# Graph attention with eight cores: masks made in pairs, more groups turned by exclusive or, other order at the start

### What does this kernel compute?

```
ht = (h @ W).reshape(n_nodes, 4, 32).transpose(1, 0, 2)
src = einsum('hnd,hd->hn', ht, a[:, :32, 0]);  tgt = einsum('hnd,hd->hn', ht, a[:, 32:, 0])
e = src[:, :, None] + tgt[:, None, :]
e = where(e >= 0, e, 0.01 * e);  e = where(adj > 0, e, -9e15)
h_prime = einsum('hnm,hmd->hnd', softmax(e, axis=-1), ht)
out = layernorm(x + h_prime.transpose(1, 0, 2).reshape(n_nodes, 128))
```

### What does the change do?

K of neighbouring groups is made by one instruction for 13 pairs, over a common buffer of 16 slots (the node features now lie in its second half); K has 16 slots instead of 8. Exclusive-or groups: 7 (25 to 31) instead of 4. Added groups: 6 instead of 5. The features of heads 2 and 3 are split in runs of 16 tiles (head 2 had runs of 8). At the start the own scores (`fill_srow(0)`) are made ahead of the projection, two compares of head 0 go from after the projection to between its fills on ScalarE, the sums over x move later, and 8 instead of 15 dummy products stand behind the first small product.

```diff
-    CSLOTS, KSLOTS, JSLOTS, VSLOTS = 16, 8, 2, 3
+    CSLOTS, KSLOTS, JSLOTS, VSLOTS = 16, 16, 2, 3
...
-    run_tiles = [(h, first, end) for first, end in ((0, 4), (4, 8), (8, 16), (16, 24), (24, 32)) for h in range(2)]
-    run_tiles += [(2, n * 8, n * 8 + 8) for n in range(4)] + [(3, 0, 16), (3, 16, 32)]
+    CONVERTED = tuple((k, k + 1) for k in range(G))
+    RUN_CUTS = (0, 4, 8, 16, 24, 32)
+    run_tiles = [(h, first, end) for first, end in zip(RUN_CUTS, RUN_CUTS[1:]) for h in range(2)]
+    run_tiles += [(h, first, first + 16) for h in range(2, H) for first in (0, 16)]
...
-    XOR_GROUPS = (13, 28, 30, 31)
-    ADDED_GROUPS = {9: 13, 11: 15, 16: 20, 18: 22, 24: 28}
-    BESIDES = {0: "ssssc", 1: "scsss", 2: "ss", 3: "sss", 4: "ss", 5: "scs", 6: "ccs", 7: "ss", 9: "cs", 10: "ss",
-               11: "s", 12: "sss", 13: "cs", 14: "sss", 15: "srr", 17: "sr", 18: "s", 19: "s", 20: "srss", 21: "ssm",
-               22: "d", 23: "sas", 24: "si", 25: "r", 26: "s", 27: "qsr", 28: "y", 29: "mdai"}
-    BY_VECTOR = tuple(place_of[0, n // GT] * GT + n % GT for n in range(20))
-    BEFORE_TMAX, BEFORE_TCOL, BEFORE_TDIFF = 17, 19, 20
+    PAIRS = (2, 4, 6, 8, 10, 14, 16, 18, 20, 22, 24, 26, 28)
+    UNITS = [(g, g + 1) if g in PAIRS else (g,) for g in range(ALLG) if g - 1 not in PAIRS]
+    XOR_GROUPS = (25, 26, 27, 28, 29, 30, 31)
+    ADDED_GROUPS = {11: 15, 16: 20, 18: 23, 20: 23, 22: 25, 24: 29}
+    last_of = [max([place_of[h, G - 1]] + [at for g, at in ADDED_GROUPS.items() if GROUPS[g][0] == h]) for h in range(H)]
+    BESIDES = {0: 'scscsss', 1: 'sss', 2: 'sscscss', 4: 'ssscs', 6: 'sscs', 8: 'ssscsss', 10: 'ss', 12: 's', 13: 'ss', 14: 'ssrr',
+               16: 'srr', 18: 'md', 20: 'asisq', 22: 'sys', 24: 's', 26: 'r', 28: 'rmdai', 30: 'q'}
+    BEHIND_MASKS = "y"
+    HEAD_0_AHEAD, ACT_AHEAD_AFTER = 22, (1, 5)
+    BY_VECTOR = tuple(place_of[0, n // GT] * GT + n % GT for n in (0, *range(1 + len(ACT_AHEAD_AFTER), HEAD_0_AHEAD)))
+    BEFORE_TMAX, BEFORE_TCOL, BEFORE_TDIFF = 18, 19, 20
...
-    SUM_AFTER = {3: 2, 6: 3, FILLS - 1: 4}
+    SUM_AFTER = {3: 2, FILLS - 1: 3}
+    LAST_SUM_AT = 3
     TOTAL_AT = 4
-    WARM, HOLE, IDLE = 29, 6, 6
-    ROW_AFTER = 1
...
+                if p in ACT_AHEAD_AFTER:
+                    compare(own_tiles.pop(0))
                 if p in SUM_AFTER:
                     sum_nodes(SUM_AFTER[p])
-            act.wait_ge(proj_read, FILLS)
...
+                if g == LAST_SUM_AT:
+                    sum_nodes(len(SUMS) - 1)
...
+            def make_k(unit):
+                first, last, count = unit[0], unit[-1], len(unit)
+                chunks_of = [GROUPS[g][1] for g in unit]
+                slots = [below_slot[g % CSLOTS] for g in unit]
+                dve.wait_ge(adj_converted, chunks_of[-1] + 1)
+                if last >= KSLOTS:
+
+                    dve.wait_ge(group_summed, max(read_for_good(g - KSLOTS) for g in unit if g >= KSLOTS) + 1)
+                dve.wait_ge(below_ready, by_act_before((last + 1) * GT))
+                if by_vector_before((last + 1) * GT) > by_vector_before(first * GT):
+                    dve.wait_ge(below_by_vector, by_vector_before((last + 1) * GT))
+                if count == 1 or chunks_of[0] < chunks_of[-1]:
+                    of_edges = edges[:, chunks_of[0]:chunks_of[-1] + 1, :].bitcast(u32)
+                else:
+                    of_edges = edges[:, chunks_of[0], :].bitcast(u32).unsqueeze(1).broadcast_to([P, count, GC // 4])
+                step_of = slots[-1] - slots[0] if count > 1 else 1
+                nc.vector.scalar_tensor_tensor(kmat[:, first % KSLOTS:first % KSLOTS + count, :].bitcast(u32),
+                                               of_edges, MINUS_BITS,
+                                               below_slots[:, slots[0]:slots[-1] + 1:step_of, :].bitcast(u32),
+                                               ALU.bitwise_or, ALU.bitwise_and).then_inc(k_ready, count)
...
-            for g in range(ALLG - 1):
-                if g:
-                    make_k(g)
-                if by_xor(g):
-                    make_j(g)
-                if g == TOTAL_AT:
+            chunks, banks_left = list(CONVERTED[1:]), [(h, i) for h in range(H - 1) for i in range(HEAD_BANKS)]
+            for unit in UNITS[:-1]:
+                if unit[0]:
+                    make_k(unit)
+                for g in unit:
+                    if by_xor(g):
+                        make_j(g)
+                if TOTAL_AT in unit:
...
-            combine("q", left["q"].pop(0))
-            combine("y", left["y"].pop(0))
+            for what in BEHIND_MASKS:
+                combine(what, left[what].pop(0))
...
-            keep_busy(WARM // 2)
+            keep_busy(WARM)
             pe.wait_ge(amask_ready, 1)
             nc.tensor.matmul(wa_place.rearrange("p e h -> p (e h)"), w_t, amask[:, :, :].rearrange("p e h -> p (e h)"),
                              start=True, stop=True).then_inc(wa_filled, 1)
-            keep_busy(WARM - WARM // 2)
+            keep_busy(WARM_BEHIND)
+            pe.wait_ge(wsrc_ready, 1)
+            pe.wait_ge(x_in[0], 16)
+            fill_srow(0)
...
-                if p == ROW_AFTER:
-                    pe.wait_ge(wsrc_ready, 1)
-                    fill_srow(0)
```

More of the change, by code:

```diff
@@ L67, in graph_attention_residual_norm @@
     place_of = {group: g for g, group in enumerate(GROUPS)}
-    last_of = [place_of[h, G - 1] for h in range(H)]
     below_slot = [g // 2 if g % 2 == 0 else OWN_CSLOTS + (g // 2 + 1) % (CSLOTS - OWN_CSLOTS) for g in range(CSLOTS)]
-    run_tiles = [(h, first, end) for first, end in ((0, 4), (4, 8), (8, 16), (16, 24), (24, 32)) for h in range(2)]
-    run_tiles += [(2, n * 8, n * 8 + 8) for n in range(4)] + [(3, 0, 16), (3, 16, 32)]
+    CONVERTED = tuple((k, k + 1) for k in range(G))
+    RUN_CUTS = (0, 4, 8, 16, 24, 32)
+    run_tiles = [(h, first, end) for first, end in zip(RUN_CUTS, RUN_CUTS[1:]) for h in range(2)]
+    run_tiles += [(h, first, first + 16) for h in range(2, H) for first in (0, 16)]
     TINY = float(2.0 ** -100)
@@ L106, in graph_attention_residual_norm @@
     SUMS_AHEAD = 2
-    SUM_AFTER = {3: 2, 6: 3, FILLS - 1: 4}
+    SUM_AFTER = {3: 2, FILLS - 1: 3}
+    LAST_SUM_AT = 3
     TOTAL_AT = 4
-    WARM, HOLE, IDLE = 29, 6, 6
-    ROW_AFTER = 1
+    WARM, WARM_BEHIND, HOLE, IDLE = 21, 8, 6, 6
     def by_xor(g):
@@ L141, in graph_attention_residual_norm @@
         wts = sb("wts", [P, 2 * F + 2], fp32)
-        xT = sb("xT", [P, N], fp32)
         y = sb("y", [P, NT, F], fp32)
         edges = sb("edges", [P, G, GC], u8)
-        own_below = sb("own_below", [P, OWN_CSLOTS, GC], u8)
+        below_slots = sb("below_slots", [P, CSLOTS, GC], u8)
         kmat = sb("kmat", [P, KSLOTS, GC], u8)
@@ L175, in graph_attention_residual_norm @@
         warmed = sb("warmed", [P, 1], fp32)
+        xT = below_slots[:, OWN_CSLOTS:CSLOTS, :].rearrange("p s c -> p (s c)").bitcast(fp32)
         xoT = xT[:, 0:ROWS]
@@ L184, in graph_attention_residual_norm @@
         a_cols = wts[:, 2 * F:2 * F + 2]
-        late_below = xT[:, :].bitcast(u8).rearrange("p (s c) -> p s c", c=GC)
-        below = [own_below[:, i, :] if i < OWN_CSLOTS else late_below[:, i - OWN_CSLOTS, :] for i in below_slot]
+        below = [below_slots[:, i, :] for i in below_slot]
         parts = [own_parts[:, v, :, :].rearrange("p t c -> p (t c)") for v in range(VSLOTS)]
@@ L298, in compare @@
                         act.wait_ge(scores_copied, 1)
+                if k == own_tiles_after_projection:
+                    act.wait_ge(proj_read, FILLS)
+                elif k < own_tiles_after_projection:
+                    act.wait_ge(proj_read, (b * GT + i) // PER + 1)
                 if k == first_late:
@@ L315, in _ @@
             first_late = next(k for k in own_tiles if below_slot[k // GT] >= OWN_CSLOTS)
+            own_tiles_after_projection = own_tiles[len(ACT_AHEAD_AFTER)]
             def sum_nodes(n):
@@ L385, in _ @@
                 [P, H - 1, P])).then_inc(wsrc_ready, 1)
[L387 to L408, removed]
+            def convert(first, end):
+                for k in range(first, end):
+                    dve.wait_ge(adj_in[k], 16)
+                nc.vector.tensor_scalar(edges[:, first:end, :].bitcast(u32), edges[:, first:end, :].bitcast(u32), EDGE_SHIFT,
+                                        EDGE_BITS, ALU.logical_shift_right, ALU.bitwise_and).then_inc(adj_converted, end - first)
@@ L429, in copy_s @@
                     "p j h -> p h j")).then_inc(s_copied, 1)
+            own_fills = list(OWN_FILLS)
             for k in BY_VECTOR[:BEFORE_TMAX]:
-                if k in OWN_FILLS:
-                    copy_s(OWN_FILLS.index(k))
+                while own_fills and k >= own_fills[0]:
+                    copy_s(OWN_FILLS.index(own_fills.pop(0)))
                 compare(k)
@@ L447, in _ @@
             by_vector_left = list(BY_VECTOR[BEFORE_TDIFF:])
-            convert(0)
```

(22 more changed lines are left out.)

### What does the profiler show before the change?

How to read it: one execution, slowest core, us unless ns; L and a number is a source line. 1 busy time by engine, 2 the same in 40 slices (tenths; PEclk the granted TensorE clock), 3 DMA queues, 4 the chain that set the end, 5 groups by cost and what they waited for, 6 DMA issues and landing times.

```text
span 93.5 us, 2774 instructions; the slowest of 8 cores (92.6 to 93.5 us)
## 1 busy us (share of the span) xinstructions
PE 82.2 (88%) x1144; PEld 78.2 (84%) x1144; DVE 79.9 (85%) x177; ACT 76.6 (82%) x138; POOL 17.7 (19%) x34
## 2 busy tenths in 40 slices
PE   5499879989999999999999999999999999998000
PEld 5398679547889999999999999999999999997000
DVE  0230799989999999999999999999999999767990
ACT  5216299999999999999999999999999999990020
POOL 5989994000000000003120003300000300000000
PEclk9999999999999999999999999999999999999985
DMA  2979799999999999970895002990000370000003
GB/s 30 260 204 340 213 90 69 77 70 71 75 74 71 79 70 72 72 53 0 90 91 50 7 0 25 95 107 5 0 7 0 40 82 0 0 7 0 0 0 112
DMA packets 3180, 6.33 MB, mean 68 GB/s; under 512 B 352, under 2 KB 736, under 8 KB 3168
## 3 DMA queue, kind: packets, MB, share of 16 engines
q0 software_dynamic: 1872, 3.41, 47.2%
q1 hardware_dynamic: 1152, 2.62, 10.4%
q10 hardware_dynamic: 144, 0.13, 0.4%
HBM read 10.88 MB, written 0.26 MB: 119 GB/s over the span
## 4 chain that ended last, share of the span: by engine, by line
PE 69%; DVE 19%; issue 4%; DMA 3%; DVEq 1%; ACT 1%
PE acc L726 62%; DVE own_below L418 6%; DMA wts<-weights 3%; PE acc L699 3%; DVE own_parts L468 2%; DVE kmat L405 2%; PE acc L682 2%; DVE own_parts L463 1%; DVE y L652 1%; PE acc L678 1%; DVE stats L635 1%; DVE heads L616 1%; DVE s_negative L411 1%; DVE edges L389 1%; DVE y L628 1%
## 5 line engine op out<-in xcount | busy, mean ns | idle before, releaser
L726 PE MATMUL acc<-own_parts,kmat 128*128 128x198 bf16 (+1 forms) x592 | 48.0, 234 | 0.2
L726 PEld LDWEIGHTS acc<-own_parts,kmat 128*128 128x128 fp8e4 x592 | 43.6, 96 | 0.5 <-DVE kmat L405 0.5
L309 ACT ACTIVATE xT<-srows,features 128x512 int8<-128x512 f32 x64 | 42.7, 972 | 0.0
L309 ACT ACTIVATE own_below<-srows,features 128x512 int8<-128x512 f32 x32 | 22.9, 1136 | 0.0
L468 DVE TENSOR_TENSOR own_parts<-own_parts 128x528 f32<-128x528 f32 (+2 forms) x32 | 22.5, 705 | 0.4
L726 PE MATMUL acc<-own_parts,edges 128*128 128x99 bf16 x368 | 20.6, 207 | 0.2 <-DVE own_parts L468 0.2
L726 PEld LDWEIGHTS acc<-own_parts,edges 128*128 128x128 fp8e4 x368 | 18.6, 96 | 0.4 <-DVE own_parts L468 0.4
L286 POOL DMA_DIRECT2D kmat<-edges x5 | 4.3, 862 | 54.1 <-PE acc L726 54.1
L405 DVE SCALAR_TENSOR_TENSOR kmat<-edges,xT 128x512 uint32<-128x512 uint32 x16 | 10.9, 683 | 0.9 <-ACT xT L309 0.9
L463 DVE TENSOR_TENSOR own_parts<-features,et 128x528 f32<-128x528 f32 (+2 forms) x16 | 11.3, 704 | 0.2 <-ACT et L342 0.2
L405 DVE SCALAR_TENSOR_TENSOR kmat<-edges,own_below 128x512 uint32<-128x512 uint32 x16 | 11.0, 685 | 0.2 <-ACT own_below L309 0.2
(11 more groups left out here) (68 smaller groups left out, 47.1 us busy)
## 6 DMA issues: line engine op xcount, KB each, us to landing
edges<-adj_t POOLq DMA_DIRECT2D x8, 256.0 KB, 20.3
xT<-x_t SPq DMA_DIRECT2D x3, 512.0 KB, 8.4
kmat<-edges POOLq DMA_DIRECT2D x5, 256.0 KB, 4.6
xT<-x_t SPq DMA_DIRECT2D x2, 256.0 KB, 4.0
y<-x_own SPq DMA_DIRECT2D x1, 256.0 KB, 9.4
wts<-weights SPq DMA_DIRECT2D x1, 129.0 KB, 2.9
out<-y ACTq DMA_DIRECT2D x1, 128.0 KB, 1.9
out<-y SPq DMA_DIRECT2D x1, 128.0 KB, 1.9
```

The lines of the kernel that those rows point to most:

```text
L309: nc.scalar.activation(below[g % CSLOTS][:, i * ROWS:(i + 1) * ROWS].bitcast(i8), srow[h] if h else s_negative[:, :], ACT.Sign, bias=t[:, ...
L726: return nc.tensor.matmul(sums(h, j)[:, of], masks[:, cols].bitcast(fp8), parts16[h % VSLOTS][:, b * GT + i, 1::2][:, of], start=b == 0 an ...
```

### What were the times without the change?

| what | value |
|---|---|
| time, median of 3 runs | 95.83 us (95.8 to 96.66) |
| the profiled execution's own time | 95.27 us |
| its span, slowest core (all: 92.6 to 93.5) | 93.5 us |
| busy: TensorE / VectorE / ScalarE | 82.2 / 79.9 / 76.6 us |
| granted TensorE clock, mean | 0.985 of full speed |
| chain that ended last: `PE acc L726` | 62% of the span |
| 16 products of 99 columns (80.11 to 80.85) | 0.74 us |
| 16 products of 198 columns (22.65 to 24.09) | 1.44 us |
| one compare on ScalarE, start to start (4 from 77.06 to 79.34) | 0.57 us |
| one K on VectorE, start to start (72.07 to 72.67) | 0.60 us |
| one copy of a fill by ScalarE (4 from 15.94, 1.67 us busy) | 0.4 us |
| VectorE busy in each 5 us from 30 to 75 us | 4.90 to 5.00 us |

### What was expected?

The prediction took the last J, set by ScalarE's last compare, to bound the kernel, with TensorE's saving only slack and VectorE about even. That compare about 1.3 us sooner gave 95.8 - 1.3 = 94.5 us, range 93.5 to 95.8.

### What happened to the run time?

The edit cost 1.9% of the run time.

The changed kernel is slower: 98.36 us median of 4 runs against 95.95 us of the kernel before; the ratio of the comparable runs is 1.0187, 95% interval [1.0125, 1.0248], which is 1.8 us. The profiled execution took 97.2 us, its slowest core spans 95.4 us (all: 94.6 to 95.4) where before it was 93.5 us.

The account below looks back on a forecast made before the run.

Parts of the forecast that it names:

- ScalarE's last compare: At the kernel's end: it sets the last J, comes about 1.3 us sooner, at 81.1, and the last J ends near 82.6.
- about even: VectorE's work: savings of 1 to 2 us in pairs and 0.4 to 0.9 in split steps, against 2.1 us more.
- three J: On VectorE: three more J from the added exclusive-or groups cost 3 x 0.7 = 2.1 us.
- the merging: On VectorE: one long instruction for two short ones saves at most 155 ns, 1 to 2 us in 13 pairs.
- The start: Own scores ahead of the projection: VectorE's compares start about 1.2 us sooner, the exponentials at 19.90 follow by about that.
- the rival that the prediction named at 97.0 us: On VectorE: a paired K waits for both groups' compares before two J, VectorE falls behind; chance of over 1% slower 0.09.

### Why was the prediction wrong?

**The outcome and its main cause.** 94.5 us was forecast, a gain of 1.3; the kernel lost 1.9% instead (ratio 1.0187). The cause is the place of one instruction in VectorE's fixed order: the conversion of edge chunk 2 now stands ahead of the second K, and its transfer has not landed. VectorE stood 1.86 us at it and 0.77 us at a later conversion; the two waits came to 2.1 to 3.9 us on the cores of the profiled run, where the kernel before had none. With nothing but the conversions set later, the mean span fell from 95.35 to 93.74 us, and in a second measurement to 93.68; the kernel before had 93.6 and 93.45 us beside them.

**The failed step.** The prediction let the last J be set by ScalarE's last compare, and put VectorE down as "about even". Both engines did meet at the end of the kernel before; this was carried over without asking what VectorE would meet on its way, so its waits for the edges stood at nothing. They measured 2.6 us on the slowest core. ScalarE's last compare did end 1.0 us sooner, but VectorE reached the last K only 3.2 us behind it, and the last J ended at 86.1 us where 82.6 was forecast.

The rows to see it were there. The kernel before converts chunk 2 at 25.28 us without a wait, which only says that it had landed by then. The queue of the edges moves about 72 GB/s, 3.6 us for each 256 KB (an estimate by division; in the changed kernel chunk 2 was waited for until 24.70 and chunk 4 until 31.86, which makes 3.6 us each). Its transfers run until about 41.4 us by the GB/s row of the page before, so five of them back chunk 2 lands near 23.4 us, by the same estimate (with the early conversion alone it was waited for until 24.1 to 24.7). A conversion brought to about 22.8 us is ahead of that.

**Why an earlier start did not help.** The transfers of the edges come at their own pace. On every core of the changed kernel chunk 2 was waited for until 24.0 to 25.2 us, whether VectorE came to it at 21.3 us (a core that then stood 2.9 us) or at 23.1 (1.1 us). Whatever the start gains in front of such a wait is lost in it. With the early conversion alone in the kernel before, whose VectorE comes 0.6 us later in the mean, the wait was 1.4 us in the mean instead of 2.1 and the one for chunk 4 was missing; the mean span grew by 0.9 us, the time by 0.3% [-0.2, 0.9].

By the Trainium skill ("PSUM — Partial Sum Buffer", section "Engine vs sequencer instructions") the queues of ScalarE, VectorE and GpSimd are strictly first in, first out. The trace agrees: during the 1.86 us split steps and a K that needed nothing of chunk 2 stood behind it.

**The sum of VectorE.** Its last J starts 2.11 us later than before (85.44 against 83.33). The parts: it starts on the first split 0.63 us sooner; 2.63 us of waits for edges; 0.48 us of a wait for J's buffer; 1.10 us of waiting for ScalarE at the end is gone. That leaves 0.73 us of work and small gaps, and the forecast terms make 0.6 of them: three J at 0.65 us, less 0.07 us for each of 13 pairs (1.13 against 2 x 0.60 us from start to start) and for each of 6 split steps. So "about even" was nearly right for the work, the merging being worth 0.9 us in the pairs, just under the 1 to 2 us of the forecast. For such merging the Trainium skill ("Perfetto Trace Analysis", section "Optimizing Scalar/DVE Operations") gives about 60 ns of overhead of a VectorE instruction on SBUF and a profiled latency of about twice that; the trace agrees with 70 ns from start to start and 2 x 685 - 1217 = 153 ns of durations.

**Is it the added load instead?** No. With exclusive-or groups 28 to 31 only, three J fewer and 2 us more on TensorE, the ratio was 1.0158 [1.0069, 1.0248] and VectorE waited 2.27 us for TensorE; with all seven J and only the conversions set later the loss was gone but for about 0.2 us of span. **Is it TensorE's clock?** No. The gap dropped it to the lower level (0.50 of full speed, 1.2 GHz) for about 3.4 us on seven of eight cores; the core without the drop spanned 95.0 us like the others; with the gap filled by dummy products the clock stayed at 1.0 and the span was 95.20 instead of 95.35 us.

**The start was over-estimated.** About 1.2 us were forecast, by the own scores ahead of the projection; the exponentials came 0.63 us sooner on the slowest core (19.27 against 19.90), 0.7 us in the mean of the eight. VectorE's compares did begin 1.37 us sooner (9.26 against 10.63), but it stood 0.55 us for the second fill and had 18 compares instead of 17 (0.40 us each) ahead of the largest score. ScalarE's last compare came 1.0 us sooner there and 0.8 us in the mean, 1.3 was forecast. A term that the forecast had at nothing is the price of the two products of the own scores at their new place. Slowest cores, the changed kernel and the one before:

```profile
5.21 2.04 PE L696 MATMUL acc<-below_slots,wsrc 128*128 128x512 f32 x2
8.77 1.02 PE L678 MATMUL acc<-xT,wsrc 128*128 128x512 f32 x2
```

They took 2.0 us on six of the eight cores of the changed kernel, and the projection starts behind them. On the other two they took 1.1 us, and there the exponentials came earliest, at 17.52 and 18.30 us. No run changed this term alone, so that it made up the missing part of the gain is likely and not shown.

**What the forecast gain needed.** With the conversions in place the kernel was no faster than before: on four of six cores read VectorE stood 0.3 to 1.3 us in front of the pair of groups 28 and 29, and 2.1 us of combining steps behind it then held up the K of group 30. This is the rival that the prediction named at 97.0 us, a paired K waiting for both groups' compares, but it showed only once the main stall was gone. That 97.0 lay near the measured times was luck: in the changed kernel the pair did not wait. With part of those steps moved into the wait as well, the ratio to the kernel before was 0.9899 [0.9824, 0.9974], with times of 94.69 to 95.56 us. So a gain was in the change, about 1% with two places in the order of `BESIDES` altered; as they stood, they cost all of it and 1.9% more. Which parts of the change bring that 1% was not measured apart.

### What carries over to other kernels?

Where an engine works through a fixed order, ask for each moved instruction not only what it costs but when its input lands: put the arrival of every transfer beside the time at which the new order comes to it, and remember that an earlier start makes such a wait longer. Merging two instructions saves one start (0.07 us here) but waits for the later of two inputs, so work that is ready belongs in front of it, not behind it. A low clock beside a gap can be a mere consequence of it: fill the gap and see whether the time moves.

### What did the runs show of the hardware?

- In the changed kernel a gap of 1.9 us on TensorE with another of 0.5 us behind it was followed by half clock (0.50) for 3.4 us, and gaps of 3.1 and 0.2 us on another core likewise. Gaps of 1.1 and 0.5 us on a third core left the clock at 1.00, as did waits of 0.4 and 0.3 us with the conversions set later, and a single gap of 2.0 us in the kernel before with the early conversion.
- Eight transfers of 256 KB that add the edges onto what stands in SBUF kept the DMA engines busy (share 1.04 to 1.06) from 15 to 40 us at 70 to 77 GB/s; from the end of the wait for chunk 2 to the end of that for chunk 4 it was 6.6 to 7.4 us on the eight cores of the changed kernel.
- The two products of 512 columns in float32 for the own scores took 1061 to 1193 ns each on six of the eight cores of the changed kernel (5.2 to 7.2 us on the slowest), though the granted clock reads 1.00 there; on the other two they took 592 to 667 ns. The same ones at 8.8 us on the slowest core of the kernel before took 592.
